# Blank slots spread over 128 rows, the second sort moved between maxima and their update, and two record blocks loaded ahead, in a graph network kernel

## Chip, cores and metric

One NeuronCore of a Trainium2 chip runs the whole program. The metric is the device time of one execution in microseconds (us), the median over the runs.

## Reference

A pre-norm stack of four graph layers over 3125 nodes of 256 features and 50000 edges (`src`, `dst`; `dst` is drawn with a square, so low nodes have many edges).

```
h = relu(layernorm(x)); x += gat(h)     # 4 heads: segment max over src of leaky(h_l[src]+h_r[dst]),
                                        # exp, segment sum, weighted sum of h[dst]
h = relu(layernorm(x)); x += gcn(h)     # 2 convolutions: sum over edges of norm * (h W)[src], by dst
h = relu(layernorm(x)); x += edgeconv(h)# sum of x[src] * (edge_attr_64 W_edge), by dst; batch norm
h = relu(layernorm(x)); x += meshnet(h) # 3 steps: relu(tables + edge_attr_3 W), layer norm, sum by dst
```

## The kernel before

**Slots.** Edges are sorted twice, by `src` for the attention layer and by `dst` for all the rest. Nodes fall into 25 tiles of 125. The edges of a tile fill units of 256 slots (`G`=2 blocks of 128, one slot per partition), and a tile begins with a new unit. `UNITS` is 220 whatever the input, so there are 56320 slots; those without an edge are blank. Counted on the drawn inputs, the edges take 203 units in the sort by `src` and 208 in the sort by `dst`, so the last 17 (12) units are wholly blank, and each tile's last unit is blank in part.

**Gathers.** For each unit, GpSimd (`gather`, L651) issues two indirect DMAs of 128 rows (L670) into a ring of four slots: in the maximum stage ("max") from `rows_h` (a row of 260 numbers per node) by the list `SIDX`, in the stages l1a, l1b, l2, e0, e1, e2 from `rows` by `DIDX`. A blank slot's index is N, the one added row of `rows_h` (zeros and -1e30), in `SIDX`, and 0 in `DIDX`, since a blank record's header is -1 and then zeros. A gather for unit v waits until unit v-4 has been used, and in "max" also until its spill was written.

**The first sort** (up to some 390 us) gives each edge a place. Of the edges' values, `KP`=224 columns are brought into place by one-hot matmuls (`permuted`), the other 176 by indirect DMAs to `by_src`, which was blanked with `LOC`; the sum of both is `VAL` (L1138).

**The maximum stage**, one unit after another:
- SyncE (`spill_unit`, L533) writes each gathered unit to `spill`, for the attention stage.
- VectorE (`maxima`, L1209) makes a one-hot of unit v (L1206), does one part of the second sort (`sort_beside`, L1159, while v < 168), then waits for TensorE's transposes of unit v-3, takes their maxima with two reduces (L1219), waits for these by `cu.link`, loads the tile's number into a register, and updates `MX` (L1226).
- The parts of the sort: v=2 to 51 mask and scan the 25 tiles by turns (L1147, L1151), 66 to 115 mask and place (L1156), five long reduces between 118 and 138 (L1184), thresholds from 146 to 157.
- ScalarE (`candidates`, L790) makes 8 tiles per unit from the one-hot and the gathered row; it waits for TensorE's unit v-2.
- TensorE (L1684) transposes them; unit v waits until `MX` has had unit v-2.

**Records.** After its 220 spills SyncE waits for `placed`=2 (the second sort's places, v=142) and loads blocks of 8 edge columns into `record` (L542 from the input, L545 from `header`), two slots by turns. GpSimd, having issued the last gather of "max", waits for a block and scatters its 8 columns to `by_dst` (L647): 50 blocks, 400 indirect DMAs, beside the attention stage. When all are out, SyncE reads the headers back (`lists_in["dst"]`, two DMAs: the first 64 blocks of slots, then 376) for `take_list` (L1350), on which the gathers of l1a wait. In l1a SyncE also stores `turned_of` (L563), and VectorE adds each unit's sum to `ACC` (`accumulate`, L1127), as in all scatter stages.

In e0, e1, e2, VectorE adds the gathered rows to the products (L1535).

`turns(eng, total, ring, head, ...)` writes the first `head` steps out and puts the rest in a loop of `ring` steps.

Of the kernel before, what the change touches and what calls it, by code (L numbers as in the profile page):

```python
# [16 lines left out]
F32 = mybir.dt.float32  # L17
# [3 lines left out]
ALU = mybir.AluOpType  # L21
# [3 lines left out]
N, D, E = 3125, 256, 50000  # L25
# [6 lines left out]
RING = 4  # L32
# [10 lines left out]
CH = 8  # L43
# [3 lines left out]
HALF = 10  # L47
MHEAD = 80
SHEAD = 168
SPLITS = (0, 32, UNITS)  # L50
LHEAD = 28
LATE = 24
# [77 lines left out]
def build(nc, x, src, dst, edge_attr_3, edge_attr_64, edge_weight, L0_gnn_W, L0_gnn_a_l, L0_gnn_a_r,  # L130
# [4 lines left out]

    by_dst = nc.dram_tensor("by_dst", (128 * BLOCKS, REC), F32, kind="Internal").ap()
    by_src = nc.dram_tensor("by_src", (128 * BLOCKS, 1), F32, kind="Internal").ap()
    rows_h = nc.dram_tensor("rows_h", (N + 1, AW), F32, kind="Internal").ap()
    spill = nc.dram_tensor("spill", (128 * UNITS, G * AW), F32, kind="Internal").ap()
    rows = nc.dram_tensor("rows", (N, D), F32, kind="Internal").ap()  # L140

# [4 lines left out]
    with ExitStack() as ctx:  # L146
# [3 lines left out]
        def sem(name):  # L150
            return ctx.enter_context(nc.semaphore(name))
# [97 lines left out]
        weight_parts = Y[:, 7 * EC:9 * EC].bitcast(BF16)[:, 0:3 * EC].rearrange("p (k j) -> p k j", k=3)  # L249
        hot_block = KEEP[:, 0:PR * BLOCKS // 2].bitcast(F16).rearrange("p (r n) -> p r n", r=PR)  # L250
        hot_row = KEEP[:, 2000:2000 + PR * 128].bitcast(F16).rearrange("p (r k n) -> p r k n", r=PR, k=2)
        pad_row = ACC[0:1, 15 * EC + BLOCKS // 2:15 * EC + BLOCKS // 2 + AW]
        IOTAH = ACC[:, 15 * EC:15 * EC + BLOCKS // 2].bitcast(F16)
        minus_local = Y[:, 9 * EC:10 * EC]
        VAL = SH[:, BLOCKS:2 * BLOCKS]
# [22 lines left out]
        blank_out = sem("blank_out")  # L278
        pairs_blank = sem("pairs_blank")
        pad_out = sem("pad_out")  # L280
        placed = sem("placed")
        attr_landed = [sem(f"attr_landed{r}") for r in range(2)]
        scattered = [sem(f"scattered{r}") for r in range(2)]
# [225 lines left out]
        def _(sp):  # L509
            def load(out_, in_, s):  # L510
                sp.dma_start(out_, in_).then_inc(s, 16)

            load(raw["src"], src.rearrange("(p j) -> p j", p=P), edges_in)
            load(raw["dst"], dst.rearrange("(p j) -> p j", p=P), edges_in)
            sp.wait_ge(blanked, 5)
            load(by_src.rearrange("(p b) c -> p (b c)", p=128), LOC, pairs_blank)
            load(rows_h[N:N + 1, :], pad_row, pad_out)
            load(weight_in, edge_weight.rearrange("(p j) -> p j", p=P), inputs_in)
            load(attr_in, edge_attr_3.rearrange("(p j) c -> p (j c)", p=P), inputs_in)
            load(X[:, :].rearrange("p (t n) -> p t n", t=T), x.rearrange("(t p) n -> p t n", p=P), inputs_in)  # L520
# [12 lines left out]
            def spill_unit(v, r, on):  # L533
                sp.wait_ge(landed[r], (laps(v, r, RING) + 1) * 16 * G)
                sp.dma_start(spill[bass.ds(v * 128, 128), :], gat[:, r, :, :].rearrange("p g c -> p (g c)")
                             ).then_inc(spilled[r], 16)
            turns(sp, UNITS, RING, RING, 0, spill_unit)
            sp.wait_ge(placed, 2)

            def attrs(v, r, on):  # L540
                wait_past(sp, scattered[r], laps(v, r, 2) * 16 * CH)
                sp.dma_start(record[:, r, :, HW:REC],  # L542
                             edge_attr_64.rearrange("(p j) c -> p j c", p=P)[:, bass.ds(v * CH, CH), :]
                             ).then_inc(attr_landed[r], 16)
                sp.dma_start(record[:, r, :, 0:HW], header[:, bass.ds(v * CH * HW, CH * HW)]  # L545
                             .rearrange("p (j c) -> p j c", c=HW)).then_inc(attr_landed[r], 16)
            turns(sp, EC // CH, 2, 2, 0, attrs)
            for r in range(2):
                sp.wait_ge(scattered[r], EC // CH // 2 * 16 * CH)
# [61 lines left out]
        @block.gpsimd  # L611
        def _(pool):
            pool.iota(IOTA[:, :], pattern=[[1, UNITS]], base=0, channel_multiplier=0,
                      allow_small_or_imprecise_dtypes=True).then_inc(consts, 1)
            pool.iota(IOTAH[:, :], pattern=[[1, BLOCKS]], base=0, channel_multiplier=0,
                      allow_small_or_imprecise_dtypes=True).then_inc(consts, 1)
            pool.iota(IOTAB[:, :], pattern=[[1, 128]], base=0, channel_multiplier=0,
                      allow_small_or_imprecise_dtypes=True).then_inc(consts, 1)
            pool.memset(ONES[:, :], 1.0).then_inc(consts, 1)
            pool.memset(IDENT[:, :], 0.0).then_inc(consts, 1)  # L620
            pool.memset(EPSC[:, :], EPS).then_inc(consts, 1)
            pool.memset(IDENTB[:, :], 0.0).then_inc(consts, 1)
            pool.wait_ge(consts, 7)
            pool.affine_select(out=IDENTB[:, :], in_=IDENTB[:, :], compare_op=ALU.not_equal, fill=1.0, base=0,
                               pattern=[[-1, 128]], channel_multiplier=1).then_inc(consts, 1)
            pool.affine_select(out=IDENT[:, :], in_=IDENT[:, :], compare_op=ALU.not_equal, fill=1.0, base=0,
                               pattern=[[-1, 128]], channel_multiplier=1).then_inc(consts, 1)

            pool.affine_select(out=LTRI[:, :], in_=ONES[:, :], compare_op=ALU.is_ge, fill=0.0, base=-1,
                               pattern=[[1, 128]], channel_multiplier=-1).then_inc(consts, 1)  # L630

            pool.wait_ge(placed, 1)
            pool.wait_ge(pairs_blank, 16)
            for k in range(KP, EC):
                pool.indirect_dma_start(
                    by_src, bass.IndirectOffsetOnAxis(ap=place_of["src"][:, k:k + 1], axis=0),
                    value[:, k:k + 1], None).then_inc(pairs_out[(k - KP) // CH % 2], 16)

            def scatter_records():
                pool.wait_ge(placed, 2)  # L640
                pool.wait_ge(blank_out, 16 * (BLOCKS // 22))
                for v in range(EC // CH):
                    r = v % 2
                    pool.wait_ge(attr_landed[r], (v // 2 + 1) * 32)
                    for j in range(CH):
                        k = v * CH + j
                        pool.indirect_dma_start(  # L647
                            by_dst, bass.IndirectOffsetOnAxis(ap=place_of["dst"][:, k:k + 1], axis=0),
                            record[:, r, j, :], None).then_inc(scattered[r], 16)

            def gather(name, table, width, index):  # L651

                q = GATHERS.index(name)
                used, before = USERS[name]
                if name == "l1a":
                    pool.wait_ge(msgs, UNITS)
                elif q:
                    last, n = USERS[GATHERS[q - 1]]
                    pool.wait_ge(last, n + UNITS)

                for v in range(UNITS):
                    r = v % RING
                    if name == "l1a" and v == SPLITS[1]:
                        pool.wait_ge(lists_ready["dst"], 2)
                    if v >= RING:
                        pool.wait_ge(used, before + v - RING + 1)
                        if name == "max":
                            pool.wait_ge(spilled[r], 16 * (v // RING))
                    for g in range(G):
                        pool.indirect_dma_start(  # L670
                            gat[:, r, g, 0:width], None, table,
                            bass.IndirectOffsetOnAxis(ap=index[:, v * G + g:v * G + g + 1], axis=0)
                            ).then_inc(landed[r], 16)

            pool.wait_ge(lists_ready["src"], 1)
            await_rows(pool, "l0")
            await_folds(pool)
            pool.wait_ge(pad_out, 16)
            gather("max", rows_h, AW, SIDX)
            scatter_records()  # L680
            pool.wait_ge(lists_ready["dst"], 1)
            for name in ("l1a", "l1b"):
                await_rows(pool, name)
                gather(name, rows, D, DIDX)
            await_rows(pool, "l2in")
            gather("l2", rows, D, DIDX)
            for s in range(S3):
                await_rows(pool, "l3in" if s == 0 else f"next{s - 1}")
                gather(f"e{s}", rows, D, DIDX)
# [196 lines left out]
        def _(dve):  # L886
# [3 lines left out]

            flat = msg[:, :, :, :].rearrange("p r g c -> p (r g c)")
            dve.memset(flat, 0.0).then_inc(blanked, 1)
            dve.memset(SH[:, :], 0.0).then_inc(blanked, 1)
            dve.memset(pad_row[:, 0:D], 0.0).then_inc(blanked, 1)
            dve.memset(pad_row[:, D:AW], -BIG).then_inc(blanked, 1)
            dve.wait_ge(blanked, 4)
            dve.memset(flat[:, 0:22 * REC].rearrange("p (j c) -> p j c", c=REC)[:, :, 0], -1.0).then_inc(blanked, 1)


            dve.wait_ge(edges_in, 16 * 2)  # L900
# [96 lines left out]
            headers()  # L997
            dve.tensor_copy(at_row, place_i)
            link(dve.tensor_copy(at_block, place_j))
            link(dve.tensor_copy(place_i, value))  # L1000
            dve.tensor_scalar(place_j, place_i, HALF, None, ALU.logical_shift_right)
            link(dve.tensor_scalar(place_i, place_i, (1 << HALF) - 1, None, ALU.bitwise_and))
            dve.tensor_copy(low, place_i)
# [205 lines left out]
            def maxima(v, r, on):  # L1209
                if on(0):  # L1210
                    hot_pair(oh[:, r, :, 0:P], psum[0][:, 0:P], v, ALU.not_equal).then_inc(max_oh, 1)
                if isinstance(v, int) and v < SHEAD:
                    nonlocal mask_sent
                    mask_sent = sort_beside(v, mask_sent)
                if on(3):
                    dve.wait_ge(max_rows, v - 2)
                    wait_past(dve, max_done, v - 3)
# [2 lines left out]
                            wide[:, 3, D + 2 * k:D + 2 * k + 2],  # L1220
                            psum[2 + 2 * ((r + 1) % 2) + k][0:P, :].rearrange("p (h e) -> p h e", h=2), AX_X, ALU.max)
                    cu.at(v - 3)
                    cu.link(ins)
                    dve.sem_inc(apart, 1)
                    t = tiles.at(v, r)
                    dve.tensor_tensor(MX[:, bass.ds(t * HEADS, HEADS)], wide[:, 3, D:AW],  # L1226
# [615 lines left out]
```

## Time and profile before

| what | value |
|---|---|
| median of 3 runs | 6010.48 us (6008.73 to 6011.9) |
| the profiled execution's own time | 6008.02 us |
| its span | 6005.9 us |
| busy: TensorE / VectorE / ScalarE / GpSimd | 69% / 68% / 39% / 61% |
| DMA | 803 MB, mean 134 GB/s |
| granted TensorE clock, mean | 0.826 |

No engine is busy throughout. The stages follow one another, each with its own limit: first sort to about 390 us, "max" to 1042, attention to 1600, l1a from 1697 to 2280, l1b to 2914, l2 to 3601, e0 to 4371, e1 to 5106, e2 to 5846.

### The profile page before, as it was taken

The page shows a single profiled execution, that of the slowest core. Times are in us where ns is not written, and L with a number is a line of the kernel's source. Part 1 is how long each engine was busy: PE and PEld are TensorE (multiplying, and loading weights), DVE is VectorE, ACT ScalarE, POOL GpSimd, SP SyncE. Part 2 cuts the span into 40 slices and gives each one's busy share as a digit, 9 for nine tenths or more (in the row PEclk, how much of TensorE's full clock was granted, in tenths as well). Part 3 has the DMA queues.
Part 4 walks back from the last instruction along what each step waited for, and adds up shares of the span by engine and source line. Part 5 has one row for each costly group of instructions (what it writes and reads, how often), then busy time and mean ns, then how long its engine had stood idle before and what let it go on. Part 6 is the DMA issues. An engine that isn't in the chain of part 4 may idle for free.

```text
span 6005.9 us, 104385 instructions
## 1 busy us (share of the span) xinstructions
PE 4173.5 (69%) x20572; PEld 2900.9 (48%) x20573; DVE 4081.5 (68%) x13205; ACT 2314.9 (39%) x6796; POOL 3642.5 (61%) x3670
## 2 busy tenths in 40 slices
PE   4766665888656666776477766777777777767774
PEld 3235555565444544444344445555555555545552
DVE  8987776777755555333566657777777777777766
ACT  1038877774322221000011111465524555255552
POOL 3756665887757773777267760577706776077750
PEclk6775555777778886666599998999989999899998
DMA  6136657666576663333345560466715666066660
GB/s 202 18 86 185 180 176 164 149 148 161 125 143 183 183 173 90 105 105 105 43 117 131 131 113 24 135 184 181 169 27 163 183 181 155 27 179 181 181 142 21
DMA packets 630873, 803.09 MB, mean 134 GB/s; under 512 B 314165, under 2 KB 469161, under 8 KB 630726
## 3 DMA queue, kind: packets, MB, share of 16 engines
q0 software_dynamic: 172672, 419.96, 28.7%
q1 hardware_dynamic: 393262, 294.45, 16.9%
q10 hardware_dynamic: 64792, 87.10, 5.3%
q8 instruction: 46, 0.75, 0.1%
q14 instruction: 101, 0.83, 0.0%
HBM read 638.15 MB, written 160.78 MB: 133 GB/s over the span
## 4 chain that ended last, share of the span: by engine, by line
DVE 26%; POOL 25%; issue 22%; DMA 11%; PE 6%; DVEq 6%; ACT 3%; SPq 0%; ACTq 0%; POOLq 0%
POOL gat L670 17%; POOL by_dst L647 8%; DMA gat<-rows,DIDX 7%; DVE msg L1535 5%; DVE small L1527 5%; DVEq L362 3%; PE ps L1610 3%; ACT small L877 2%; DVE wide L1219 2%; PE ps L1664 2%; DVE KEEP L1100 1%; DMA turned_of<-msg 1%; DMA BT<-BT 1%; DVE KEEP L1098 1%; DMA gat<-rows_h,SIDX 1%
## 5 line engine op out<-in xcount | busy, mean ns | idle before, releaser
L670 POOL DMA_INDIRECT gat<-rows,DIDX x2640 | 2513.5, 952 | 1642.3 <-issue 716.9
L1127 DVE TENSOR_TENSOR ACC<-ps,ACC 125x256 f32 (+2 forms) x1540 | 635.0, 412 | 852.6 <-PE ps L1664 593.8
L1664 PE MATMUL ps<-msg,ohw 128*125 128x258 f32 (+1 forms) x3520 | 1015.8, 414 | 10.8 <-ACT ohw L867 10.6
L1664 PE MATMUL ps<-gat,oh 128*125 128x256 f32 x1760 | 708.2, 544 | 418.5 <-DMA gat<-rows,DIDX 256.8
L1664 PEld LDWEIGHTS ps<-gat,oh 128*125 128x125 f32 x1760 | 416.9, 262 | 631.2 <-issue 322.5
L1664 PEld LDWEIGHTS ps<-msg,ohw 128*125 128x125 f32 x3520 | 644.4, 203 | 95.7 <-ACT ohw L867 14.5
L1799 PE MATMUL ps<-BT,DH 125*128 x1320 | 368.0, 279 | 443.5 <-DVE msg L1535 304.7
L790 ACT ACTIVATE msg<-oh,gat 128x125 f32<-128x125 f32 x1760 | 527.0, 385 | 306.1 <-DMA gat<-rows_h,SIDX 188.8
L1684 PE MATMUL ps<-IDENT,msg 128*125 128x128 f32 x1760 | 429.1, 421 | 231.9 <-DVE MX L1226 156.9
L647 POOL DMA_INDIRECT by_dst<-BT x400 | 498.1, 1245 | 144.4 <-issue 120.4
L867 ACT ACTIVATE ohw<-DH,small 128x125 f32<-128x125 bf16 x1320 | 454.6, 392 | 337.5 <-DVE small L1522 335.6
L873 ACT ACTIVATE msg<-msg 128x512 f32<-128x512 f32 x660 | 415.8, 630 | 430.7 <-DVE msg L1535 430.7
L670 POOL DMA_INDIRECT gat<-rows_h,SIDX x440 | 417.4, 949 | 265.3 <-ACT msg L790 116.3
L1684 PEld LDWEIGHTS ps<-IDENT,msg 128*125 128x125 f32 x1760 | 371.7, 312 | 289.2 <-issue 151.6
L1527 DVE BATCH_NORM_STATS2 small<-msg 128x6 f32<-128x256 f32 x1320 | 494.0, 416 | 2.1 <-ACT msg L873 2.1
L1535 DVE TENSOR_TENSOR msg<-ps,gat 128x512 f32<-128x512 f32 x660 | 445.3, 675 | 45.0 <-DMA gat<-rows,DIDX 41.7
L1799 PEld LDWEIGHTS ps<-BT,DH 125*128 125x128 bf16 x1320 | 129.2, 98 | 715.6 <-issue 707.1
L1115 DVE TENSOR_SCALAR oh<-IOTA,DH 128x125 f32<-128x125 f32 x1320 | 378.2, 345 | 0.2 <-issue 0.2
L1800 PE MATMUL ps<-BT,DH 125*128 x1320 | 366.3, 277 | 0.0
L1802 PE MATMUL ps<-SH,DH 96*128 96x256 bf16 x1320 | 363.9, 276 | 0.0
L1801 PE MATMUL ps<-KEEP,DH 125*128 x1320 | 361.4, 274 | 0.0
L1664 PE MATMUL ps<-msg,oh 128*125 128x256 f32 x880 | 254.7, 413 | 150.1 <-DVE msg L1431 77.2
(284 smaller groups left out, 6935.2 us busy)
## 6 DMA issues: line engine op xcount, KB each, us to landing
DH<-turned_of SPq DMA_DIRECT2D x660, 192.0 KB, 2.6
spill<-gat SPq DMA_DIRECT2D x220, 260.0 KB, 2.8
gat<-spill ACTq DMA_DIRECT2D x220, 260.0 KB
gat<-rows,DIDX POOLq DMA_INDIRECT x2640
turned_of<-msg SPq DMA_DIRECT2D x220, 192.0 KB, 2.5
by_dst<-msg SPq DMA_DIRECT2D x20, 792.0 KB, 17.2
ohT<-by_dst SPq DMA_DIRECT2D x220, 64.0 KB
BT<-in_edge_attr SPq DMA_DIRECT2D x50, 250.0 KB
```

Of the source, the lines that this page charges most:

```text
L647: pool.indirect_dma_start(by_dst, bass.IndirectOffsetOnAxis(ap=place_of["dst"][:, k:k + 1], axis=0), record[:, r, j, :], None).then_inc(sc ...
L670: pool.indirect_dma_start(gat[:, r, g, 0:width], None, table, bass.IndirectOffsetOnAxis(ap=index[:, v * G + g:v * G + g + 1], axis=0)).the ...
L790: ins = act.activation(cand[:, r % 2, h, g, :], oh[:, r, g, 0:P], ACT.Identity, bias=gat[:, r, g, D + h:D + h + 1], scale=-BIG)
L867: ins = act.activation(ohw[:, o % 2, g, :], tring[:, k, g * 128:g * 128 + P], ACT.Copy, scale=small[:, 8 + o * 2 + g:9 + o * 2 + g])
L873: act.activation(msg[:, o, :, 0:D], msg[:, o, :, 0:D], ACT.Relu).then_inc(msg_relu, 1)
L1115: ins = dve.tensor_scalar(dest[:, r, g, 0:P], (IOTAB if dest is ohb else IOTA)[:, 0:P], head_[:, bass.ds(col, 1)], None if scale is None e ...
L1127: dve.tensor_tensor(A[:, bass.ds(t * aw, width)], psum[6 + r % 2][0:P, 0:width], A[:, bass.ds(t * aw, width)], ALU.add).then_inc(acc_done, 1)
L1527: ins = dve.bn_stats(small[:, 16 + g * 6:22 + g * 6], msg[:, o, g, 0:D])
L1535: dve.tensor_tensor(msg[:, o, :, 0:D], psum[2 + o % 2][:, :].rearrange("p (g f) -> p g f", g=G), gat[:, o, :, 0:D], ALU.add).then_inc(msgs, 1)
L1664: ins = pe.matmul(psum[6 + r % 2][0:P, 0:width], lhs(g), rhs(g), start=(g == 0), stop=(g == G - 1))
L1684: ins = pe.transpose(psum[2 + 2 * (r % 2) + h // 2][0:P, (h % 2) * 256 + g * 128:(h % 2) * 256 + g * 128 + 128], cand[:, r % 2, h, g, :], ...
L1799: pe.matmul(place, own_T, BTB[0:P, bass.ds(t * 2 * D, D)], start=True, stop=False)
```

## The change

Blank slots: `rows_h` gets 128 added rows instead of one, and a blank slot on partition p asks for row N+p in `SIDX` and for row p in `DIDX`. For this `LOC` and the blank records' second number hold p, one more step of GpSimd (an iota) and one of VectorE (a copy) at the start; since `LOC` now adds p to the values that the matmuls bring, p is taken off them first (one more subtraction before L1000). Maximum stage: `sort_beside` comes after the two reduces and before the wait for them. Records: SyncE writes out 200 spills instead of 4, and after the 200th waits for `placed` and loads record blocks 0 and 1.

```diff
+EARLY = 200
-    rows_h = nc.dram_tensor("rows_h", (N + 1, AW), F32, kind="Internal").ap()
+    rows_h = nc.dram_tensor("rows_h", (N + 128, AW), F32, kind="Internal").ap()
-        pad_row = ACC[0:1, 15 * EC + BLOCKS // 2:15 * EC + BLOCKS // 2 + AW]
+        pad_row = DH[:, 3000:3000 + AW]
...
-            sp.wait_ge(blanked, 5)
+            sp.wait_ge(blanked, 6)
+            sp.wait_ge(slots_blank, 1)
             load(by_src.rearrange("(p b) c -> p (b c)", p=128), LOC, pairs_blank)
-            load(rows_h[N:N + 1, :], pad_row, pad_out)
+            load(rows_h[N:N + 128, :], pad_row, pad_out)
...
                 sp.dma_start(spill[bass.ds(v * 128, 128), :], gat[:, r, :, :].rearrange("p g c -> p (g c)")
                              ).then_inc(spilled[r], 16)
-            turns(sp, UNITS, RING, RING, 0, spill_unit)
-            sp.wait_ge(placed, 2)
-
-            def attrs(v, r, on):
-                wait_past(sp, scattered[r], laps(v, r, 2) * 16 * CH)
+                if isinstance(v, int) and v == EARLY - 1:
+                    sp.wait_ge(placed, 2)
+                    for k in range(2):
+                        load_records(k, k)
+
+            def load_records(v, r):
                 sp.dma_start(record[:, r, :, HW:REC],
                              edge_attr_64.rearrange("(p j) c -> p j c", p=P)[:, bass.ds(v * CH, CH), :]
                              ).then_inc(attr_landed[r], 16)
                 sp.dma_start(record[:, r, :, 0:HW], header[:, bass.ds(v * CH * HW, CH * HW)]
                              .rearrange("p (j c) -> p j c", c=HW)).then_inc(attr_landed[r], 16)
+            turns(sp, UNITS, RING, EARLY, 0, spill_unit)
+
+            def attrs(v, r, on):
+                if isinstance(v, int):
+                    return
+                wait_past(sp, scattered[r], laps(v, r, 2) * 16 * CH)
+                load_records(v, r)
...
+            pool.iota(LOC, pattern=[[0, BLOCKS]], base=0, channel_multiplier=1,
+                      allow_small_or_imprecise_dtypes=True).then_inc(slots_blank, 1)
...
-            dve.memset(SH[:, :], 0.0).then_inc(blanked, 1)
+            dve.memset(SH[:, BLOCKS:2 * BLOCKS], 0.0).then_inc(blanked, 1)
...
+            dve.wait_ge(slots_blank, 1)
+            dve.tensor_copy(flat[:, 0:22 * REC].rearrange("p (j c) -> p j c", c=REC)[:, :, 1], LOC[:, 0:22]).then_inc(blanked, 1)
...
-            link(dve.tensor_copy(place_i, value))
+            link(dve.tensor_tensor(adjust, value, at_row, ALU.subtract))
+            link(dve.tensor_copy(place_i, adjust))
...
                 if on(0):
                     hot_pair(oh[:, r, :, 0:P], psum[0][:, 0:P], v, ALU.not_equal).then_inc(max_oh, 1)
-                if isinstance(v, int) and v < SHEAD:
-                    nonlocal mask_sent
-                    mask_sent = sort_beside(v, mask_sent)
                 if on(3):
                     dve.wait_ge(max_rows, v - 2)
                     wait_past(dve, max_done, v - 3)
...
                     cu.at(v - 3)
-                    cu.link(ins)
+                    reduced = cu.mark(ins)
+                if isinstance(v, int) and v < SHEAD:
+                    nonlocal mask_sent
+                    mask_sent = sort_beside(v, mask_sent)
+                if on(3):
+                    cu.await_(reduced)
                     dve.sem_inc(apart, 1)
                     t = tiles.at(v, r)
                     dve.tensor_tensor(MX[:, bass.ds(t * HEADS, HEADS)], wide[:, 3, D:AW],
```

## Rows read from the trace of the kernel before

**Rows 1.** The page, chain that ended last, shares of the span

```profile
DVE 26%; POOL 25%; issue 22%; DMA 11%; PE 6%; DVEq 6%; ACT 3%; SPq 0%; ACTq 0%; POOLq 0%
```

**Rows 2.** Line L1226 by stretch: stretch, us, busy (updates), clock, DMA share, GB/s

```profile
588.20:734.30 146.10, 8.00 (x49) 0.51 0.61 181
...
891.50:971.00 79.50, 5.28 (x32) 0.59 0.72 208
971.00:1042.50 71.50, 3.28 (x20) 0.54 0.80 135
```

**Rows 3.** Groups and waits, 588 to 734 us; last row GpSimd, 891 to 971

```profile
L790 ACT ACTIVATE msg<-oh,gat 128x125 f32<-128x125 f32 x400 | 121.1, 385 | 25.5 <-PE ps L1684 25.5
PE ps L1684 <- DVE MX L1226: 42.6, 48, 1.3
L670 POOL DMA_INDIRECT gat<-rows_h,SIDX x65 | 61.4, 945 | 19.8 <-issue 17.7 <-DMA spill<-gat 1.5 <-ACT msg L790 0.6
```

**Rows 4.** Timeline of "max": start, us, operation [idle before]; last row in the loop

```profile
434.88 2.04 PE L1684 MATMUL ps<-IDENT,msg 128*125 128x128 f32 x8 [0.76 <-DVE MX L1226]
...
444.11 0.41 DVE L1206 TENSOR_TENSOR oh<-ps,SH 128x250 f32<-128x250 f32 x1
444.44 0.63 DVE L1147 TENSOR_SCALAR ps<-Y,IOTA 125x400 f32<-125x400 f32 x1
444.97 1.28 DVE L1219 TENSOR_REDUCE wide<-ps 125x2 f32<-125x512 f32 x2
446.83 0.16 DVE L1226 TENSOR_TENSOR MX<-wide,MX 125x4 f32 x1 [0.58 <-DVE wide L1219]
...
931.55 0.16 DVE L1226 TENSOR_TENSOR MX<-wide,MX 125x4 f32 x1 [0.24 <-DVE wide L1219]
```

**Rows 5.** Line L1127 (one per unit) by stretch: stage ends beside stretches before

```profile
2233.00:2280.70 47.70, 5.45 (x13) 0.50 0.80 113
2773.00:2873.00 100.00, 16.97 (x40) 0.67 0.38 104
2873.00:2915.00 42.00, 5.52 (x13) 0.50 0.84 71
...
4233.00:4333.00 100.00, 15.54 (x39) 1.00 0.67 175
4333.00:4371.60 38.60, 5.37 (x13) 0.84 0.75 87
```

**Rows 6.** Chain, a gather of l2 and one at e0's end; then waits, 4330 to 4365

```profile
3375.40 2.76 DMA gat<-rows,DIDX
4335.42 11.98 DMA gat<-rows,DIDX
...
  DVE msg L1535: 9.2, 7
```

**Rows 7.** Timeline of SyncE, first record loads, and GpSimd's first scatter

```profile
1036.45 0.32 SPq L542 DMA_DIRECT2D BT<-in_edge_attr  x1
...
1042.67 2.29 SPq L545 DMA_DIRECT2D BT<-BT  x1
1044.45 1.22 POOL L647 DMA_INDIRECT by_dst<-BT  x1 [12.88 <-DMA BT<-BT]
```

**Rows 8.** Chain in "max": one gather's landing and one spill's

```profile
939.49 3.41 DMA gat<-rows_h,SIDX
943.07 2.62 DMA spill<-gat
```

**Rows 9.** Timeline of VectorE, first step of `take_list`

```profile
1686.81 0.22 DVE L1354 CAST DIDX<-DH 128x64 int32<-128x64 f32 x1 [2.05 <-DMA DH<-by_dst]
```

**Rows 10.** DMA issues (KB, us to landing), and the chain at l1a's start

```profile
DH<-by_dst SPq DMA_DIRECT2D x1, 1504.0 KB, 40.3
1700.35 20.16 DMA turned_of<-msg
```

**Rows 11.** Timeline of VectorE, its first work on the edges

```profile
8.75 0.39 DVE L904 MEMSET Y<- 125x400 f32 x1 [4.26 <-DMA Y<-in_dst]
```

More of the change, by code:

```diff
@@ L280, in build @@
         pad_out = sem("pad_out")
+        slots_blank = sem("slots_blank")
         placed = sem("placed")
```

## Prediction

> **What bounds the kernel now.** I read the page's chain first, then one per-unit line of each stage cut into stretches, then timelines and waits where a stretch was slower than its neighbours. The chain passes through VectorE 26%, GpSimd 25%, bare issue 22% and DMA 11% [rows 1], so each part is weighed in its own stage.
>
> In "max" the updates of `MX` come every 146.1/49 = 2.98 us while the sort masks and places (its other such phase, masks and scans, has 147.2 for 49 and isn't shown), and 79.5/32 = 2.48 once the sort is over [rows 2]. At 3.0 VectorE sets the pace: TensorE waits for `MX` in 48 of 49 units, ScalarE for TensorE [rows 3]. Inside a step, start to start: one-hot 0.33, mask 0.53, reduces 1.28, then 0.58 idle, update [rows 4]. At 2.48 GpSimd is the limit: 65 gathers take 61.4 busy and 19.8 idle, nearly all of that issue, 1.25 us each, 2.5 per unit [rows 3].
>
> The last 71.5 us of "max" hold 20 updates, 3.6 us each [rows 2], and all later gather stages end alike: 13 updates in 47.7 us (l1a), 42.0 (l1b), 38.6 (e0), against 100/40 = 2.5 in l1b and 100/39 = 2.56 in e0 before [rows 5]. e1 and e2 end like e0, l2 (41.6) like l1b. These are the wholly blank units, 17 in one sort, 12 in the other. A gather whose 128 slots ask for one row lands in 11.98 us, one of real edges in 2.76, and VectorE waits 9.2 us for such gathers in e0 [rows 6]. GB/s fall to 71 in l1b's end while the DMA engines are 0.84 busy [rows 5]: the reads are slow, not many.
>
> **Blank slots.** Nothing is removed: 128 reads per gather remain, of 128 different neighbouring rows. If they land as real edges' do, a blank unit costs the stage's ordinary pitch. Twelve intervals to the end:
> - l1a: 47 less 12 x 2.6 = 31, plus 1 for the slow stores beside them: 15.
> - l1b and l2: 41 less 12 x 2.53 = 30.5: 10.5 each, 21.
> - e0, e1, e2: the 9.2 us of waiting, of which 0.2 may return in the loop's register loads: 9 each, 27.
> - "max": 71 less 19 x 2.5 = 47.5, so 23.5; I take 23, as the first of the 20 intervals are not blank.
>
> Sum 86. No row shows 128 neighbouring rows asked for by up to eight gathers at once. Bounds: nearest the real edges' 2.76 us, all 86, and by my estimate up to 8 more from partly blank units; at the other end the 11.98 us of one row, nothing. I take the full value, because what is special about the slow case is one address.
>
> **Sort between reduce and update.** The same VectorE work in another order. Today the 0.58 us after the reduces is dead: semaphore, then register load. With a part of the sort in between, 0.53 (mask) or about 0.9 (scan) of work covers it. A pair of steps goes from 6.0 to 6.0 - 0.5 - 0.58 = 4.92, 2.46 each. What is late next is GpSimd at 2.5, with ScalarE close behind (121.1 us busy for 50 units, 2.42 [rows 3]). With three engines this near I take 2.54: 293.3 - 98 x 2.54 = 44. The other 52 steps with or between parts gain less: parts that end in a wait of their own keep the register load exposed and save about 0.25 (12 threshold steps, 3 us), five long reduces 0.4 each (2), the rest 1: 6. Together 50. The wait for TensorE's unit v-3 now has no sort ahead of it. TensorE gets that unit released by the update two steps earlier and needs about 0.3 + 2.04, while VectorE passes a whole step (2.46) and a one-hot (0.33) first: 0.4 us to spare, so nothing. Bounds: nothing, if the gap stays; and 293.3 - 245 + 10 = 58, if GpSimd's 2.5 is met exactly.
>
> The trace has the reduce's dependent 0.58 us behind it, and 0.24 in the loop, where the register is loaded already [rows 4]. The Trainium skill says the opposite of waits ("VectorE: DVE Perf Modes", The DRAIN you can't avoid): chained operations pay the drain anyway and a semaphore costs nothing extra, so count operations, not waits. By that rule this part brings nothing and the sum is 50 smaller; it is the first rival.
>
> **Records at unit 199.** GpSimd now waits 12.88 us between the last gather and the first scatter [rows 7]. With blocks 0 and 1 in place, it begins at once: relative to the end of the maxima, scatters start about 11 us earlier (now 2.1 us after the last update, which begins at 1042.3; then, a landing of 3.4 [rows 8], candidates of 2.4, transposes of 2.0 and a reduce and update still follow the last gather, some 9 us). That path ends in the header read. VectorE's own path (attention, projection, clearing) is nearly as long: `take_list` waits only 2.05 us for the list [rows 9]. So the start of l1a gains 2, at most. But the second header read takes 40.3 us to land, and behind it a store of `turned_of` takes 20.16 and holds l1a until 1721 [rows 10]. If the read starts 11 us earlier in quiet time, that stall ends some 10 earlier. Against it, projected rows must be stored beside the read and may land later. Both: +10; bounds 0 and 14.
>
> The cost: queued behind the loads on SyncE are spills 200 to 219, and GpSimd's gather v+4 waits for spill v. The four load instructions hold SyncE from 1036.45 to 1044.96, 8.5 us [rows 7]. Spill 200 would have gone 2.5 us after spill 199, so it is 6 late; a gather at 2.5 pitch needs spill v about 8.6 us after its own issue (2.2 to issue, 3.4 to land, 0.4, and 2.62 for the spill [rows 8]), and has 10: 1.4 spare. Stall about 5, bounds 0 and 9. `placed` has long been reached and costs nothing. At GpSimd's pace it isn't made up.
>
> **Start.** The iota, the copy and 128 rows instead of one fall while VectorE waits for the edges, idle 4.26 us until 8.75 [rows 11]: nothing; without that cover about 1 us. The subtraction lies on VectorE's path: at most the 0.63 of a mask of the same 125x400 [rows 4]; -0.6.
>
> **Sum.** 86 + 50 + 10 - 5 - 0.6 = 140.4. From the profiled execution's own 6008.0 that gives 5867.6; the median of runs lies 2.5 above it: 5870.
>
> **Rivals.**
> - *The gap stays.* The register load and the wait still come in front of the update, after the sort's part. For: parts that end in a wait show it. Against: the queue loads and VectorE's data path overlap elsewhere (no idle between one-hot and mask [rows 4]). Without the 50: 5920.
> - *Spreading doesn't help.* The rows are neighbours, and all gathers in flight ask for the same 128. If blanks stay as slow: 5870 + 86 = 5956; half, 5913. Against: the real low nodes are asked for repeatedly too, and land in 2.76.
> - *Records collide.* No gain at l1a, stall 9: 5870 + 10 + 4 = 5884.
> - *Slower.* The update of unit v-3 comes after the sort part, and TensorE waits for it. If this made TensorE and VectorE alternate on one unit instead of two (0.3 + 2.04 transposes, 0.1, reduces 1.28, part 0.7, update 0.2 = 4.6 us a step), 168 steps would cost 168 x (4.6 - 2.95) = 277 more than now, less the 90 of the other parts: about 6195. It decides from 90/168 = 0.54 us per step above today's. Against: TensorE is released two units ahead, and the update stands where it stood relative to the one-hots.
>
> **How the numbers follow.** The forecast with its collisions 0.76, the gap stays 0.11, spreading brings half or less 0.09, slower 0.03, and 0.01 for no change. All best bounds together give 140 + 8 + 8 + 4 + 5 = 165 saved and 5843; I reach to 5835 below, and above to 5935, which takes in the rival of the gap and half of the spreading one. The likeliest case's own range is 5840 to 5895. A measurement tells about 0.2% (12 us) from no change: faster 0.96, the same 0.01, slower 0.03.
>
> **What would show it.** The updates L1226 at 2.5 to 2.6 us in both mask phases, idle before them under 0.1 beside a mask or scan; "max" about 70 us shorter (50 + 23 - 5). One gap of some 5 us in GpSimd's gathers near unit 204. First scatter directly behind the last gather. `turned_of` no longer 20 us, or ending earlier. The last 12 accumulates of l1b in 30 us, not 41, gathers at the ends near 2.8. The prediction is wrong if the mask phases stay at 3.0, if the stage ends keep 3.4 us per unit, or if VectorE's reduces begin to wait for TensorE.

## Result and the profile after

The changed kernel takes 5858.69 us (median of 4 runs, 5856.68 to 5864.75) against 6009.6 for the kernel before: ratio 0.9752, 95% interval 0.9735 to 0.9768, faster by 151 us. 5870 was forecast, 140 us faster. The profiled execution's span is 5855.3, 150.6 under the 6005.9 of before.

The page's chain, shares of the span by engine, beside [rows 1]:

```profile
DVE 29%; issue 22%; POOL 16%; PE 10%; DMA 10%; DVEq 7%; ACT 5%; ACTq 0%; SPq 0%; POOLq 0%
```

GpSimd went from 25% to 16%: its record scatters, 7.6% of the chain before, aren't on it in this trace. In the trace of its second run (`changed_again` below) they are, with 7.6% again. Two paths lead to l1a's start, and they are nearly of a length: VectorE waited 0.91 us for the list in that run, and in this one the list was there 2.7 us before its turn.

The update of `MX` (now L1244) by stretch; columns as in [rows 2]. The first three stretches are the masks and scans, the masks and places, and the steps without a part of the sort; the last is the blank end with the two updates before:

```profile
400.00:523.60 123.60, 7.66 (x49) 0.65 0.72 214
...
561.10:687.00 125.90, 8.04 (x49) 0.67 0.71 213
...
838.10:908.30 70.20, 4.60 (x28) 0.62 0.72 213
...
920.60:972.80 52.20, 3.22 (x19) 0.60 0.65 194
```

The mask phases run at 2.52 and 2.57 us a unit, where [rows 2] has 2.98. They now have the pace of the steps without sort, 2.51. The granted clock of TensorE rose in them too, from 0.51 [rows 2] to 0.67; that isn't the cause of the gain, as VectorE set the pace before and TensorE waited for it [rows 3]. The end takes 52.2 us for 19 intervals instead of 71.2.

A pair of steps on VectorE, beside [rows 4]:

```profile
429.71 0.98 DVE L1167 TENSOR_TENSOR_SCAN KEEP<-Y,ps 125x400 f32<-125x400 f32 x1
430.61 0.16 DVE L1244 TENSOR_TENSOR MX<-wide,MX 125x4 f32 x1
430.69 0.41 DVE L1222 TENSOR_TENSOR oh<-ps,SH 128x250 f32<-128x250 f32 x1
431.04 1.29 DVE L1232 TENSOR_REDUCE wide<-ps 125x2 f32<-125x512 f32 x2
432.25 0.63 DVE L1163 TENSOR_SCALAR ps<-Y,IOTA 125x400 f32<-125x400 f32 x1
433.31 0.16 DVE L1244 TENSOR_TENSOR MX<-wide,MX 125x4 f32 x1 [0.43 <-issue]
```

Behind the scan the update follows with no gap; behind the shorter mask 0.43 us is left here, in other steps nothing. How much in all tells the group of the update from 561 to 687 us (busy, mean ns, idle before), with GpSimd's gathers in the same stretch, and then TensorE's longest wait there, beside [rows 3]:

```profile
L1244 DVE TENSOR_TENSOR MX<-wide,MX 125x4 f32 x49 | 8.0, 164 | 10.4 <-issue 7.3 <-DVE wide L1232 1.2 <-DVE ACC L1172 0.6
...
L683 POOL DMA_INDIRECT gat<-rows_h,SIDX x101 | 95.5, 946 | 31.2 <-issue 22.4 <-ACT msg L803 4.9 <-DMA spill<-gat 4.0
```

```profile
PE ps L1702 <- ACT msg L803: 37.2, 49, 2.1
```

10.4/49 = 0.21 us idle before an update. TensorE waits for ScalarE now, no longer for `MX`: VectorE has stopped setting the pace. GpSimd sets it: (95.5 + 31.2)/101 = 1.25 us a gather, 2.5 a unit, which is its pace where nothing holds it up [rows 3].

Stage ends (accumulate, now L1143, the sum of one unit) of l1a, l1b and e0, from unit 207, the last with edges, on, beside [rows 5]:

```profile
2155.20:2186.10 30.90, 5.49 (x13) 0.83 0.58 175
2777.70:2808.80 31.10, 5.49 (x13) 0.61 0.33 96
4214.90:4241.50 26.60, 5.44 (x13) 1.00 0.34 102
```

13 updates in 30.9, 31.1 and 26.6 us, not 47.7, 42.0 and 38.6. The DMA engines are 0.34 busy in e0's end instead of 0.75, while moving more per second. VectorE waits for no gather there any more.

Timeline of SyncE's record loads, then of GpSimd, its one large gap and its first scatter:

```profile
909.92 0.33 SPq L546 DMA_DIRECT2D BT<-in_edge_attr  x1
910.30 3.16 SPq L549 DMA_DIRECT2D BT<-BT  x1
913.51 3.16 SPq L546 DMA_DIRECT2D BT<-in_edge_attr  x1
916.72 2.55 SPq L549 DMA_DIRECT2D BT<-BT  x1
```

```profile
924.10 0.94 POOL L683 DMA_INDIRECT gat<-rows_h,SIDX  x1 [6.92 <-ACT msg L803]
...
964.22 1.22 POOL L660 DMA_INDIRECT by_dst<-BT  x1 [0.30 <-issue]
```

The loads hold SyncE for 9.3 us, and GpSimd stands idle for 6.92, from 917.2 on. The first scatter follows the last gather at once, beside the 12.88 us of [rows 7].

Where the 150.6 us are, from the first and last update of each stretch in both traces (l1a's fourth sum is the first that comes behind the slow store of `turned_of`):

| stretch | before | after | gained |
|---|---|---|---|
| start to `MX` of unit 200 | 971.0 | 920.4 | 50.6 |
| `MX` of unit 200 to the last | 71.2 | 52.2 | 19.1 |
| last `MX` to l1a's fourth sum | 679.1 | 672.9 | 6.2 |
| ends of l1a; l1b, l2; e0, e1, e2 (last 12 intervals) | 46.8; 40.8, 40.7; 37.6, 37.0, 37.0 | 29.9; 30.1, 29.0; 25.6, 26.9, 26.5 | 72.0 |
| the rest | | | 2.8 |

A second trace of the changed kernel has 53.7 and 671.4 in the second and third row, so a single trace is good to 1 or 2 us there.

### The profile page after: what moved, and what is told of

Read it like the earlier page. It is cut to its first block, busy times and chain, and to the rows that moved or that the text cites. A ratio compares the mean times of both kernels' runs of the same rounds, so it can differ in the third digit from the quotient of the medians.

```text
span 5855.3 us, 103850 instructions
## 1 busy us (share of the span) xinstructions
PE 4122.9 (70%) x20572; PEld 2856.3 (49%) x20573; DVE 4078.1 (70%) x13207; ACT 2311.1 (39%) x6796; POOL 3641.4 (62%) x3671
## 4 chain that ended last, share of the span: by engine, by line
DVE 29%; issue 22%; POOL 16%; PE 10%; DMA 10%; DVEq 7%; ACT 5%; ACTq 0%; SPq 0%; POOLq 0%
POOL gat L683 16%; DVE msg L1553 6%; DMA gat<-rows,DIDX 6%; DVE small L1545 5%; PE ps L1682 4%; DVEq L364 4%; PE ps L1628 3%; ACT small L890 3%; DVE wide L1232 2%; DMA gat<-rows_h,SIDX 2%; DVE KEEP L1116 1%; ACT msg L803 1%; DVE KEEP L1114 1%; PE ps L1726 1%; DVE KEEP L1113 1%
## 5 line engine op out<-in xcount | busy, mean ns | idle before, releaser
L1143 DVE TENSOR_TENSOR ACC<-ps,ACC 125x256 f32 (+2 forms) x1540 | 636.3, 413 | 836.7 <-PE ps L1682 581.6
L1702 PE MATMUL ps<-IDENT,msg 128*125 128x128 f32 x1760 | 399.4, 398 | 191.1 <-ACT msg L803 119.7
L1702 PEld LDWEIGHTS ps<-IDENT,msg 128*125 128x125 f32 x1760 | 343.6, 291 | 246.9 <-ACT msg L803 177.5
```

What stands on the lines that cost most here:

```text
L1143: dve.tensor_tensor(A[:, bass.ds(t * aw, width)], psum[6 + r % 2][0:P, 0:width], A[:, bass.ds(t * aw, width)], ALU.add).then_inc(acc_done, 1)
L1702: ins = pe.transpose(psum[2 + 2 * (r % 2) + h // 2][0:P, (h % 2) * 256 + g * 128:(h % 2) * 256 + g * 128 + 128], cand[:, r % 2, h, g, :], ...
```

## Experiments

Each was run on one chip beside the kernel before. That kernel's median was between 6001.5 and 6025.8 on the chips used, so ratios to it are compared, and absolute times only within a group. Where traces are set against the kernel before, that is its one trace, from another chip than the parts' runs. Theory throughout: the three parts add up, and blank slots were slow because all ask for one row.

**The parts alone.** `spread_only`, `order_only` and `early_only` are the kernel before with one part of the change; `without_early` is the changed kernel with the record loads back in their old place. Their edits are cuts of the diff above: the blank slots (`rows_h`, `pad_row`, `LOC`, the subtraction), the move of `sort_beside`, and the `EARLY` lines, of which `without_early` undoes

```diff
-                if isinstance(v, int) and v == EARLY - 1:
-                    sp.wait_ge(placed, 2)
-                    for k in range(2):
-                        load_records(k, k)
...
-            turns(sp, UNITS, RING, EARLY, 0, spill_unit)
+            turns(sp, UNITS, RING, RING, 0, spill_unit)
+            sp.wait_ge(placed, 2)
```

> The kernel before with blank slots spread over 128 rows alone. Theory (one row asked for by all blank slots serves its reads slowly): the six later stage ends shorten as in the changed kernel, 72 us together, the end of the maximum stage by 23, mask phases stay at 3.0 us per unit; 6010 - 95 = 5915. Rival (the parts help one another, as the freed transfers only pay with the other two parts): 5940 or more.

Measured: 5911.26 us, ratio 0.9817 (0.9801 to 0.9833), 110 us by the ratio where 95 were expected; the rival, 5940 or more, falls. In its trace the end of "max" takes 46.7 us, l1b's end 31.3, e0's 26.6, while the mask phases stay at 3.0. The first row is the update of `MX` in the second mask phase, the second its end:

```profile
589.50:737.70 148.20, 8.03 (x50) 0.50 0.60 181
976.60:1023.30 46.70, 3.21 (x20) 0.68 0.68 198
```

By the two traces the ends give 24.6 + 73.6 = 98 us, and unit 200 comes 5.5 later, at 976.5, for which there is no cause known. Part of the gap to 110 is the chip: the two other kernels with one blank row whose traces were taken on it, `order_only` and `early_only`, take 244.4 and 244.8 us for the six later ends, not the 239.9 of the kernel before. The rest isn't explained (this chip's runs of the kernel before reach from 6013.59 to 6030.8).

> The kernel before with the sort's parts behind the reduces alone. Theory (0.58 us of dead time per step is covered): mask phases at 2.52 to 2.57 us per unit instead of 3.0, the maximum stage 51 us shorter, all stage ends still slow; 6010 - 51 = 5959. Rival (the skill's rule that a wait costs nothing extra, and the gain came from faster gathers): mask phases at 3.0, 6010.

Measured: 5969.9 us, ratio 0.9915 (0.9897 to 0.9933): 51 us, between 40 and 62 by the interval. The same two stretches:

```profile
561.60:688.10 126.50, 8.03 (x50) 0.68 0.72 211
922.80:994.50 71.70, 3.12 (x20) 0.51 0.83 133
```

The masks run at 2.58, the end is as slow as before, and unit 200 comes 48.3 us sooner than in the trace of the kernel before. So the gain in the mask phases is the order's alone, without faster gathers, and the rival falls. The two parts add up: 1.83% and 0.85%, against the 2.69% of `without_early`, which has both, on the same chip.

> The kernel before with record blocks 0 and 1 loaded after spill 199 alone. Theory (one stall of GpSimd of some 5 us against an earlier header read of which little is left): within 5 us of 6010. Rival as predicted (read 11 us earlier ends 10 us earlier): 6003 or less.

Measured: 6014.84 us, ratio 0.9986 (0.9976 to 0.9995): about 8 us faster, between 3 and 14 by the interval. That doesn't separate the theory, within 5, from the rival, 7 or more. In the trace the last `MX` comes at 1047.6, 5.3 later than before, and l1a's fourth sum 671.2 us after it, 7.9 sooner: 2.6 gained up to there.

> The changed kernel with the record loads back behind the last spill. Theory (5 lost in the maximum stage, 6 gained up to the fourth unit of l1a): maximum stage 5 us shorter than in the changed kernel, no gap of 7 us in the gathers, header read about 10 us later relative to the end of attention but landing in 40 us instead of 50; total within 3 us of 5859. Rival (the loads ahead are worth the 10 predicted): 5864 or more.

Measured: 5861.47 us, ratio 0.9731 (0.9715 to 0.9747), which overlaps the changed kernel's; the total doesn't decide. The traces do: the last `MX` comes at 967.3 instead of 972.6, and no gap of that kind is in the gathers, but l1a's fourth sum comes 683.5 us after it instead of 672.9. So the loads ahead cost 5.3 and give 10.6 (6.9 and 12.2 against the second trace of the changed kernel): of the theory's two sizes the cost holds, and the gain of 6 falls to the rival's 10. Issues and timeline show where. Issues of the two header reads (KB, us to landing), and the first step of `take_list` in VectorE's timeline, first without the loads ahead:

```profile
DH<-by_dst SPq DMA_DIRECT2D x1, 1504.0 KB, 40.3
DH<-by_dst SPq DMA_DIRECT2D x1, 256.0 KB, 7.1
```

```profile
1616.10 0.22 DVE L1364 CAST DIDX<-DH 128x64 int32<-128x64 f32 x1 [7.59 <-DMA DH<-by_dst]
```

then in the changed kernel:

```profile
DH<-by_dst SPq DMA_DIRECT2D x1, 1504.0 KB, 49.7
DH<-by_dst SPq DMA_DIRECT2D x1, 256.0 KB, 15.6
```

```profile
1612.34 0.22 DVE L1372 CAST DIDX<-DH 128x64 int32<-128x64 f32 x1
```

With the faster "max" and without the loads ahead, VectorE waits 7.59 us for the list, not the 2.05 of [rows 9]; with them it waits for nothing. But the reads take 15.6 and 49.7 us where they took 7.1 and 40.3: they now begin (1594.0) beside the projection's row stores, and the second lands at about 1644 all the same. In a second run of the changed kernel (below) the records were slower, the long read began at 1603.3, behind the row stores, and landed after 41.0, at 1644 again.

**One row, two rows, eight rows.** The changed kernel with p taken modulo `BLANKS`:

```diff
+            link(dve.tensor_scalar(VAL.bitcast(I32), VAL.bitcast(I32), BLANKS - 1, None, ALU.bitwise_and))
+            link(dve.tensor_copy(LOC, VAL.bitcast(I32)))
...
+            link(dve.tensor_scalar(place_i, place_i, BLANKS - 1, None, ALU.bitwise_and))
+            link(dve.tensor_copy(adjust, place_i))
-            link(dve.tensor_tensor(adjust, value, at_row, ALU.subtract))
+            link(dve.tensor_tensor(adjust, value, adjust, ALU.subtract))
```

> The changed kernel with the blank slots spread over 2 rows instead of 128. Theory (one row hands out its reads one after another, 3.66 us per unit of 256 reads in the kernel before, 14.3 ns each): 128 reads per row and unit take 1.8 us, under the pitch of 2.5, so the stage ends run at nearly full pace and single gathers land in 3 to 6 us; total within 10 us of the changed kernel. Rival (any reading of the same few neighbouring rows is slow): ends between the two kernels, 40 us or more above the changed one.

> The same with 8 rows. Both theories: 32 reads per row and unit, 0.5 us; as the changed kernel within noise if one row is the limit. If neighbouring rows share a limit, some of the slow end is left, 10 us or more.

Measured: 5867.53 us with 2 rows, ratio 0.9751 (0.9723 to 0.978), and 5861.61 with 8, ratio 0.9741 (0.9713 to 0.977). Ends of l1b and e0 with 2 rows, columns as above:

```profile
2785.80:2816.80 31.00, 5.49 (x13) 0.62 0.34 96
4224.30:4251.60 27.30, 5.44 (x13) 0.96 0.36 102
```

Two rows already give what 128 give in these ends: the chain's two blank gathers there and in l2's end land in 3.4 and 3.3 us, against 2.7 to 2.9 with 128 rows, but the ends are no longer for it. So the rival, neighbouring rows as such, falls. The end of "max" takes 56.1 us with 2 rows and 54.2 with 8, against 52.2 and 53.7 in the two traces with 128. That isn't the blank rows' doing, but idle time of GpSimd: beyond the ordinary 0.3 between gathers it is 10.2, 7.9, 6.6 and 8.2 us in these four ends, and without it 45.5 to 46.4 us are left in each. It lies in the gap behind the record loads (8.3, 8.2, 6.9 and 8.3), and with 2 rows in a further one of 2.0. That one row's reads are served one after another is the theory that fits; where on their way they queue, no run shows.

**What the record loads and the long read hold up.** `staggered` puts the four load instructions behind spills 159, 167, 175 and 183. `list_on_act` lets ScalarE issue the second header read:

```diff
-            for k in range(2):
+            for k in range(1):
                 blocks = slice(SPLITS[k] * G, SPLITS[k + 1] * G)
...
             project("l1a", func=ACT.Relu, row_source=rows_from(Y))
+            for r in range(2):
+                act.wait_ge(scattered[r], EC // CH // 2 * 16 * CH)
+            late = slice(SPLITS[1] * G, SPLITS[2] * G)
+            act.dma_start(DH[:, :].rearrange("p (b c) -> p b c", c=HW)[:, late, :],
+                          by_dst.rearrange("(p b) c -> p b c", p=128)[:, late, 0:HW]).then_inc(lists_in["dst"][1], 16)
```

> The changed kernel once more, as the measure for the other kernels on this chip: 0.975 of the kernel before.

Measured: 5859.8 us (5853.4 to 5861.56), ratio 0.9763 (0.9746 to 0.9779).

> The changed kernel with the four record load instructions one by one, behind spills 159, 167, 175 and 183. Theory (the gap of 7 us in the gathers comes from four loads in a row holding SyncE while spills queue behind them): no gap above 2 us, last update of MX at 967 to 968 instead of 972.5, total 5 us under the changed kernel. Rival (the loads' own traffic slows spills and gathers, wherever they stand): the same loss in smaller pieces, total as the changed kernel.

Measured: 5851.42 us, ratio 0.9754 (0.9737 to 0.977), 8 less than the changed kernel on this chip, where the runs of the two touch (up to 5854.69, from 5853.4 on). The trace is the clearer: the last `MX` comes at 966.7, as without the loads ahead, and no gap in the gathers from 800 us on exceeds 1.6. One of its header loads, which took SyncE 3.16 us in the row above:

```profile
830.42 1.03 SPq L553 DMA_DIRECT2D BT<-BT  x1
```

So the traffic is harmless, and what cost 5 us is four instructions in a row: the last three of them took 2.5 to 3.2 us each, where none took more than 1.03 standing alone.

> The changed kernel with the second, long header read issued by ScalarE behind the l1a projection instead of by SyncE. Theory A (the turned_of store waits 19 us because it stands behind the read's small descriptors in SyncE's own queue): store landing under 6 us, fourth unit of l1a 12 to 17 us earlier after the end of attention, total 10 to 15 us less. Theory B (the small reads hold the 16 DMA engines, whatever the queue): store still about 19 us or the gathers as late, total within 3 us.

Measured: 5848.08 us, ratio 0.9744 (0.9728 to 0.9761), 12 less (runs up to 5854.08, those of the changed kernel from 5853.4 on). The first store of `turned_of` on the chain, after the edit and in the changed kernel:

```profile
1633.10 5.36 DMA turned_of<-msg
```

```profile
1625.53 19.09 DMA turned_of<-msg
```

Theory A holds: the store had stood behind the read's small pieces in SyncE's queue. Beside the same read on ScalarE's queue it is through in 5.4. The fourth sum of l1a comes 8.7 us after the first instead of 22 to 25. Not all of it is kept: in this trace attention took 12 us longer than in the run of the changed kernel beside it (542.3 against 530.6). Over all twelve traces it took 530.6 to 542.3, and the two kernels with the read on ScalarE are the longest (542.3 and 541.3, the next 539.7); whether the edit does that stays open.

> Both of the two edits before. If both theories hold: 15 to 20 us under the changed kernel; if neither, the same as it.

Measured: 5840.98 us (5839.31 to 5843.57), ratio 0.9734 (0.9717 to 0.975), 19 less than the changed kernel on the same chip, as the two theories add up to. It is the fastest version here; its runs and those of the changed kernel don't overlap, though the two intervals do.

## Why the prediction was right

- *Spreading, 86 us.* Measured 24.9 in "max" (unit 200 to the last, `without_early` against before; 5.8 of it spent on the stall in the changed kernel) and 72.0 in the later ends: 97. The mechanism, too many reads of one row, is shown by `spread_only` and the two-row kernel. The terms for l1a (15, measured 16.9), l1b and l2 (21, measured 22.4) hold; e0 to e2 were mis-sized: 27, measured 32.7. I counted the 9.2 us of [rows 6] from 4330 on; from 4333 to the stage's last sum, at 4371, VectorE waited 10.6 in 9 waits, and 1.1 more for TensorE, whose granted clock was 0.84 in that end and is 1.00 now.
- *Order, 50 us.* Measured 50.6 up to unit 200, with the extra subtraction in it, and 51 by the ratio of `order_only` (48.3 up to unit 200 by its trace). The pace of 2.54 was between the 2.52 and 2.57 found, and GpSimd is the next limit, as foreseen. The one wrong step is a gap under 0.1 us beside every mask: on average 0.21 stays. It costs little, as the pace is GpSimd's. VectorE waits for TensorE's transposes 2.1 us in 49 units, as foreseen nearly nothing. By the page "VectorE: DVE Perf Modes" of the Trainium skill (The DRAIN you can't avoid) a semaphore between chained operations costs nothing extra. This trace differs: without a wait the mask starts before the one-hot has ended (444.44 against 444.11 + 0.41), and before the update VectorE is idle 0.24 us where the wait stands alone and 0.58 with the register load behind it [rows 4]. The change covers wait and register load together; what the wait alone is worth no run shows.
- *Records, +10 and -5.* The stall was rightly sized (5.3 by `without_early`). That the gain comes out at the predicted 10 (10.6 by `without_early`) is luck, as both of its steps missed. The prediction gave at most 2 to an earlier start of l1a and 10 to the store of `turned_of`. The start gained 7.2 (the wait of 7.59, since the faster "max" leaves VectorE ahead of the records), and the way from l1a's first sum to its fourth only 1.6 (the store landed in 19.1 instead of 20.4), because the read that begins sooner is the slower; the remaining 1.8 lies in attention. What it called a possible loss, the collision with the row stores, came about on the reads' side. Against the kernel before the whole stretch gained 6.2, as the stretch without the loads ahead had grown by 4.4.
- *Start.* The iota, the copy and the 127 more rows left no mark: the first update of `MX` lies at 394.3, before at 394.1, and the second trace of the changed kernel has 394.1 too.
- *The sum.* 140 forecast, 150.6 found: spreading 11 more, the order 1 more, the records 5 less (6.2 - 5.8 against the kernel before, not 10 - 5), and 2.8 that no term accounts for. That the total is so near is in part errors of opposite sign.

Of the rivals, the gap that stays was worth 50 us and didn't happen; spreading that doesn't help and the slower case didn't either. Of the collision the stall came, but the gain at l1a wasn't lost. "max" is 69.7 us shorter, where about 70 were named as a sign.

## What to carry to other kernels

Padding indices that all name one row can make the padding dearer than the real work; a handful of rows, here two, is enough to end it. Work that depends on nothing belongs between a result and its reader, but look at what sets the pace next, here the gathers at 2.5 us a unit, as it caps the gain. Before a transfer is moved earlier, look at what is queued behind it and beside what it will run: a burst of loads stalled the gathers, and a read that began 9 us sooner landed no sooner.

## What the runs showed of the hardware

- 256 reads of 1 KB from one address took some 3.7 us, 14 ns each (eight units in 29.4 us at the end of e0 in the kernel before), and the DMA engines were 0.75 busy at 87 GB/s over that end; with two addresses they were 0.36 busy at 102.
- The second header read, 48128 pieces of 32 bytes, landed in 39.7 to 41.0 us in the seven executions in which it began behind the projection's row stores (the four without the loads ahead, both with ScalarE, and the changed kernel's second), and in 49.7 to 52.1 in the five in which it began beside them.
- A store queued behind it on the same issuing engine landed 0.3 to 0.7 us after the read in all ten such executions, 13.7 to 20.9 us after its own start; with the read on another engine's queue, stores beside it took 5.4 and 5.6.
